# Moving nine entries in the step tables of a fused attention and MLP layer

## The edit

Seven tables change. The fourth output product goes from (7, 2), behind that place's probability products, to (7, 1), ahead of them (VectorE's finish of it goes along). The squares of the last query/key block go from (7, 0) to (8, 0) on ScalarE; the norm products that read them stay at (8, 2). Two query/key turns go from place 4 to place 3 of steps 2 and 4, MLP turn 0 from (6, 4) to (6, 3), MLP turn 23 with its relu from (15, 2) to (15, 1), and one statistic of the layer norm from (10, 1) to (10, 2) on VectorE. XN_AT is only written differently.

```diff
--- before.py
+++ after.py
@@ -111,14 +111,14 @@
              (1, 4): ((2, 1),)}
 TAKE_V_AT = {(0, 3): (0,), (1, 0): (1,), (1, 4): (2, 3)}
 T_AT = {2: (0, 1, 2), 3: (3,)}
-QK_AT = {(2, 4): (0, 0), (3, 0): (0, 1), (3, 3): (1, 0), (4, 0): (1, 1), (4, 4): (2, 0), (5, 0): (2, 1),
+QK_AT = {(2, 3): (0, 0), (3, 0): (0, 1), (3, 3): (1, 0), (4, 0): (1, 1), (4, 3): (2, 0), (5, 0): (2, 1),
          (5, 3): (3, 0), (6, 0): (3, 1)}
 ROTATE_AT = {at: u for at, (u, turn) in QK_AT.items() if turn}
 SUM_QK_AT = {(2, 4): 0, (4, 2): 1, (5, 2): 2, (6, 1): 3}
 PLANE_AT = {(3, 4): 0, (5, 0): 1, (6, 0): 2, (7, 1): 3}
-SQUARE_AT = {(4, 2): 0, (5, 0): 1, (6, 0): 2, (7, 0): 3}
+SQUARE_AT = {(4, 2): 0, (5, 0): 1, (6, 0): 2, (8, 0): 3}
 LOW_QK_AT = {(7, 3): 3}
-O_AT = {(4, 2): 0, (5, 2): 1, (6, 2): 2, (7, 2): 3}
+O_AT = {(4, 2): 0, (5, 2): 1, (6, 2): 2, (7, 1): 3}
 O_FINAL = {(5, 0): 0, (5, 4): 1, (6, 4): 2, (7, 1): 3}
 NORM_AT = 8
 NORM_PAIR = 4 * NORM_AT + 2
@@ -126,10 +126,10 @@
 
 
 
-MLP_AT = {(6, 4): (0,), (7, 0): (1,), (7, 4): (2,), (8, 2): (3, 4), (8, 4): (5,), (9, 2): (6,), (9, 4): (7, 8),
+MLP_AT = {(6, 3): (0,), (7, 0): (1,), (7, 4): (2,), (8, 2): (3, 4), (8, 4): (5,), (9, 2): (6,), (9, 4): (7, 8),
           (10, 1): (9,), (10, 4): (10,), (11, 0): (11,), (11, 1): (12,), (11, 3): (13, 14), (12, 0): (15,),
           (12, 3): (16,), (13, 0): (17,), (13, 3): (18,), (14, 0): (19,), (14, 1): (20,), (14, 4): (21, 22),
-          (15, 2): (23,), (15, 3): (24,), (16, 0): (25,), (16, 3): (26,), (17, 0): (27,), (17, 1): (28,),
+          (15, 1): (23,), (15, 3): (24,), (16, 0): (25,), (16, 3): (26,), (17, 0): (27,), (17, 1): (28,),
           (17, 3): (29,)}
 MLP_FINAL = {(3, 4): (0,), (4, 4): (1,), (7, 3): (2,), (7, 4): (3,), (8, 4): (4,), (9, 3): (5,), (10, 0): (6,),
              (10, 1): (7,), (10, 3): (8,), (10, 4): (9,), (11, 4): (10,), (12, 3): (11,), (13, 0): (12,),
@@ -142,7 +142,7 @@
 
 
 RELU_AT = {(7, 0): (0,), (7, 2): (1,), (8, 2): (2,), (8, 4): (3,), (9, 4): (4,), (10, 2): (5,), (11, 0): (6,),
-           (11, 3): (7,), (12, 3): (8,), (13, 1): (9,), (14, 0): (10,), (14, 4): (11,), (15, 2): (12,),
+           (11, 3): (7,), (12, 3): (8,), (13, 1): (9,), (14, 0): (10,), (14, 4): (11,), (15, 1): (12,),
            (16, 0): (13,), (17, 2): (14,), (17, 4): (15,)}
 RELU_FINAL = {(4, 4): (8,), (5, 0): (9,), (8, 0): (10,), (9, 3): (11,), (10, 2): (12,), (11, 2): (13,), (12, 3): (14,),
               (14, 0): (15,)}
@@ -178,9 +178,9 @@
 SPIKES_FINAL = {(12, 4): 0, (17, 4): 1}
 BIAS_HERE_AT = {(7, 3): (0,), (10, 4): (1,)}
 BIAS_NEXT_AT = {(13, 4): (0,), (16, 1): (1,)}
-STATS_AT = {(10, 1): (0, 1), (10, 2): (2,), (10, 3): (3,), (11, 1): range(4, 7), (11, 4): (7,)}
+STATS_AT = {(10, 1): (0,), (10, 2): (1, 2), (10, 3): (3,), (11, 1): (4, 5, 6), (11, 4): (7,)}
 VAR_AT, ROOT_AT = (11, 4), (12, 0)
-XN_AT = {(16, 2): range(0, 4), (17, 4): range(4, 8)}
+XN_AT = {(16, 2): (0, 1, 2, 3), (17, 4): (4, 5, 6, 7)}
 
 
 
```

## The program it belongs to

```
xn  = layernorm(x)                                  # x: 16 x 1024 x 256, f32
q,k,v = xn Wq^T + bq, xn Wk^T + bk, xn Wv^T + bv    # 16 heads of 16
q,k = rope(q), rope(k)
a   = softmax(causal(q k^T / 4)) v
att = a Wo^T + bo
h   = square(relu(xn W_fc^T))                       # 256 -> 1024
y   = h W_proj^T                                    # 1024 -> 256
mlp = number of spikes of a 5-step threshold neuron driven by y, / 5
out = x + att + mlp
```

## The kernel as it stood

| | |
|---|---|
| median of 3 runs | 2128.23 us (2127.65 to 2129.86) |
| the profiled execution: its time / its span | 2127.47 us / 2125.6 us |
| granted TensorE clock | 0.999 of full speed |
| TensorE matmuls busy | 2088.7 us (98%) |
| ScalarE busy | 1448.5 us (68%) |
| VectorE busy | 1382.0 us (65%) |
| GpSimd busy | 1113.7 us (52%) |
| TensorE idle, waiting for the exponentials | 3.1 us at L1712, 0.9 us at L1729 |
| TensorE idle, waiting for the add into fin | 2.5 us, 13 times |

### Its profile

One profiled execution on the slowest core, in us unless ns is written; L12 is line 12 of the kernel. 1 busy time (PEld: TensorE's weight loads), 2 busy tenths in 40 slices (PEclk: granted clock), 3 DMA queues, 4 the chain that ended last, 5 costly groups with the idle time before them and its releaser, 6 DMA issues.

```text
span 2125.6 us, 67746 instructions
## 1 busy us (share of the span) xinstructions
PE 2088.7 (98%) x25532; PEld 1507.9 (71%) x25532; DVE 1382.0 (65%) x2136; ACT 1448.5 (68%) x1683; POOL 1113.7 (52%) x1070
## 2 busy tenths in 40 slices
PE   7999999999999999999999999999999999999998
PEld 6677776777767677676776767777677776767765
DVE  9576675756657566585666757667575665756645
ACT  4767767676676766767667676776767667676665
POOL 5564564645546455463645636456464554645533
PEclk9999999999999999999999999999999999999999
DMA  7444636455364553635545364453645536455344
GB/s 239 135 125 115 191 87 179 123 142 168 92 192 113 141 166 93 201 107 150 154 101 186 99 178 126 120 183 93 175 123 142 169 91 194 115 137 166 93 121 115
DMA packets 169731, 299.69 MB, mean 141 GB/s; under 512 B 25096, under 2 KB 114888, under 8 KB 157064
## 3 DMA queue, kind: packets, MB, share of 16 engines
q1 hardware_dynamic: 169224, 294.89, 48.2%
q10 hardware_dynamic: 256, 0.92, 0.2%
HBM read 174.63 MB, written 103.25 MB: 131 GB/s over the span
## 4 chain that ended last, share of the span: by engine, by line
PE 91%; ACT 3%; issue 3%; DVE 2%; POOL 1%; DMA 0%; ACTq 0%; SPq 0%; DVEq 0%; POOLq 0%
PE pair L1729 24%; PE pair L1509 18%; PE pair L1500 15%; PE pair L1712 13%; PE pair L1470 8%; PE pair L1418 5%; PE pair L1492 4%; ACT probs L903 3%; PE pair L1436 2%; PE pair L1667 1%; DVE fin L1163 0%; POOL rot L759 0%; PE pair L1740 0%; POOL h_lo L768 0%; DMA sel_in<-in_selectors 0%
## 5 line engine op out<-in xcount | busy, mean ns | idle before, releaser
L903 ACT ACTIVATE probs<-pair 128x1024 f32<-128x1024 f32 x1152 | 1141.1, 1028 | 506.2 <-PE pair L1712 504.3
L768 POOL TENSOR_TENSOR h_lo<-h_sq,h_hi 128x512 fp32r<-128x512 f32 x256 | 408.7, 1597 | 438.3 <-DVE h_hi L1216 436.5
L1509 PE MATMUL pair<-wproj_hi,h_hi 64*128 64x256 f32 x2048 | 588.5, 287 | 0.0
L1509 PE MATMUL pair<-wproj_hi,h_lo 64*128 64x256 f32 x2048 | 572.2, 279 | 0.0
L1509 PE MATMUL pair<-wproj_lo,h_hi 64*128 64x256 f32 x2048 | 571.5, 279 | 0.0
L776 POOL TENSOR_SCALAR_AFFINE_SELECT probs<-probs 128x512 f32<-128x512 f32 x512 | 373.4, 747 | 358.7 <-ACT probs L903 358.7
L1500 PE MATMUL pair<-xT_hi,wfc_hi 64*128 64x256 f32 x2048 | 548.4, 288 | 7.1 <-DVE fin L1163 2.5
L1729 PE MATMUL pair<-probs,v_sb 128*17 128x512 f32 (+3 forms) x6144 | 548.0, 489 | 0.9 <-ACT probs L903 0.9
L1500 PE MATMUL pair<-xT_lo,wfc_hi 64*128 64x256 f32 x2048 | 533.3, 279 | 0.0
L1500 PE MATMUL pair<-xT_hi,wfc_lo 64*128 64x256 f32 x2048 | 532.7, 279 | 0.0
L1712 PE MATMUL pair<-q_ring,k_ring 64*128 64x512 f32 (+3 forms) x3072 | 439.4, 354 | 10.1 <-ACT probs L903 3.1
(11 more groups left out here) (128 smaller groups left out, 2911.4 us busy)
## 6 DMA issues: line engine op xcount, KB each, us to landing
q_ring<-qk_dram SPq DMA_DIRECT2D x384, 128.0 KB
k_ring<-qk_dram SPq DMA_DIRECT2D x378, 128.0 KB
qk_dram<-planes SPq DMA_DIRECT2D x62, 512.0 KB, 3.7
qk_dram<-rot_b SPq DMA_DIRECT2D x62, 512.0 KB, 2.9
xn<-in_x SPq DMA_DIRECT2D x16, 1024.0 KB, 5.7
rs<-in_x SPq DMA_DIRECT2D x64, 256.0 KB, 2.7
acc_dram<-rs SPq DMA_DIRECT2D x64, 256.0 KB, 2.5
fin<-acc_dram SPq DMA_DIRECT2D x64, 256.0 KB, 3.6
```

Source lines behind the costliest of these rows:

```text
L768: pool.tensor_tensor(h_lo[i % HB][:, :], h_sq[i % HB][:, :], h_hi[i % HB][:, :].bitcast(F32), ALU.subtract).then_inc(h_lo_done, 1)
L903: act.activation(probs[BUFFER[n]][:, 2 * pr:2 * pr + 2, :], pair[m % NSLOT][:, :, :], ACT.Exp, scale=SCALE).then_inc(exp_done, 1)
L1509: return pe.matmul(proj_bank[:, t * D:(t + 1) * D], h[rows, a * T2 + t * P:a * T2 + (t + 1) * P], w[rows, f, :], start=i % ITEMS_OF_GROUP ...
```

## Measured

The edit hardly moved the run time (-0.18%).

The changed kernel takes 2124.29 us (median of 12 runs, 2121.49 to 2126.26) against 2128.11 us before (12 runs, 2126.39 to 2129.86): ratio 0.9982, 95% interval 0.9974 to 0.9989, so 2.3 to 5.5 us faster. The profiled execution took 2124.39 us, with a span of 2122.6 us and a granted clock of 0.999. TensorE's idle time behind the add into fin (2.5 us, 13 times, before) is gone; that behind the exponentials at L1712 went from 3.1 to 3.7 us.

The account below looks back on a forecast made before the run. TensorE was taken to bound the kernel, with only its stalls changing. The sum 2128.2 - 5.6 + 3.8 gave about 2126.4 us; the forecast was 2126.0 us, range 2121.0 to 2130.5.

Parts of the forecast that it names:

- TensorE sets the end, and only its stalls count: Whole kernel: TensorE is busy for 2088.7 of 2125.6 us, so the change can only remove or make its stalls.
- The output product ahead of the probability products frees the MLP turn at (7, 4), 0.40 us in 14 intervals: MLP turn at (7, 4): no longer held by VectorE's add, 0.40 us each, 14 times, 5.6 us gained.
- a crowded ScalarE: Steps 5 and 8: score products also wait for exponentials, 0.6 us an interval beyond the sum, giving 2135 us.
- The squares at (8, 0) make the norm products stall for 0.2 to 0.3 us, 15 times: Norm products at (8, 2): wait for squares queued behind the exponential of (8, 0), 3.0 to 4.5 us given back.
- The query/key and MLP turns moved by a place are even: Turns and score products one place away: as many switches as before, inputs ready, no gain or loss.

## Afterwards

### Why the prediction was right in its time and wrong in three of its steps

The prediction gave 2126.0 us (2121.0 to 2130.5); 2124.29 was measured, 3.8 us less than before. The main cause is one that it had put at nothing: three first turns of blocks moved one place earlier, which takes 0.26 of the 0.33 us that a loop interval of 130 us loses. That the time was met is in part luck: the terms that the prediction did count came to under half of what it gave them (0.06 against 0.15 us an interval), and the one left out made up for it.

Places are named (step, place), as in the tables, and a score half is the score products of one place; a block of the query/key projection or the MLP is made in two turns.

**TensorE sets the end, and only its stalls count.** Right. It is busy for 98% of the span before and after, and the difference in the loop lies in a few distances between its score products.

**The output product ahead of the probability products frees the MLP turn at (7, 4), 0.40 us in 14 intervals.** The mechanism was right and the size nearly: the turn starts 0.46 us earlier. That this reaches the end was wrong. With the output product's move alone the loop interval shrank by 0.06 us and the kernel's ratio was 0.9998 (0.9989 to 1.0007). The scores of (8, 1) need the bank whose exponential comes from (7, 4), and that exponential is tied to the scores of (7, 3) through ScalarE: in the changed kernel these end at 1017.87, their exponential starts at 1017.89, the next one at 1018.82, and it takes 1.03 us. With the add's stall in between nobody saw it; without the stall the scores of (8, 1) wait 0.30 us and take 0.10 us longer to their end. With that exponential halved the 0.30 us vanished. The prediction followed TensorE to its next scores, of (8, 0), and did not ask when the second next had its bank; it named waits for exponentials in step 8 only as a risk, from a crowded ScalarE.

**The squares at (8, 0) make the norm products stall for 0.2 to 0.3 us, 15 times.** Wrong in this kernel: with the squares put back at (7, 0) the interval stayed at 129.50 us against 129.49. The arithmetic held (with the exponential halved the norm products do stall, 0.26 us), but it took for granted that the scores of (8, 1) follow those of (8, 0) at once. They come 0.30 us later, so the squares are done in time. Two waits stood one behind the other, and the first hid the second; each term alone was near its size, and their sum, -0.15 us an interval, lay near the measured -0.06 only because the wait that had been missed was like the one that had been counted.

**The query/key and MLP turns moved by a place are even.** Wrong, and this is the step that missed the main cause. A block is made in two turns over the same bank, and the second waits on a semaphore that the first one's last product gives. Before, one score half stood between the two (two products, 0.23 us, at (3, 0); four products at (5, 0) and (7, 0)); after, two. The weight load of the second turn at (3, 0), timeline of the weight loads (start us, length us, idle before and what ended it), before and after:

```profile
981.39 0.19 PEld L1712 LDWEIGHTS pair<-q_ring,k_ring 64*128 64x128 f32 x2
981.85 0.19 PEld L1470 LDWEIGHTS pair<-xT_hi,wqk_hi 64*128 64x128 f32 x2 [0.27 <-PE pair L1470]
```

```profile
980.80 0.58 PEld L1712 LDWEIGHTS pair<-q_ring,k_ring 64*128 64x128 f32 x6
981.30 0.19 PEld L1470 LDWEIGHTS pair<-xT_hi,wqk_hi 64*128 64x128 f32 x2
```

Before, the load stands idle for 0.27 us behind the score half, and the turn starts late with it. After, it goes out while the scores are still loading. At (7, 0), where the change wins most, the idle time is shorter; the same rows there, before and after:

```profile
1011.87 0.31 PEld L1712 LDWEIGHTS pair<-q_ring,k_ring 64*128 64x128 f32 x4
1012.28 0.19 PEld L1500 LDWEIGHTS pair<-xT_hi,wfc_hi 64*128 64x128 f32 x2
```

```profile
1011.19 0.54 PEld L1712 LDWEIGHTS pair<-q_ring,k_ring 64*128 64x128 f32 x6
1011.73 0.19 PEld L1500 LDWEIGHTS pair<-xT_hi,wfc_hi 64*128 64x128 f32 x2
```

Before the change the load starts 0.10 us after the last score load has ended (1012.18); after it, at once (1011.73). At (5, 0) it stood idle for 0.03 us before and not at all after. From (3, 0) to (3, 1), (5, 0) to (5, 1) and (7, 0) to (7, 1) the distances fall by 0.05, 0.04 and 0.12 us, and with step 2 and smaller ones the three moves alone make 0.26 us an interval, ratio 0.9989 (0.9980 to 0.9998). Four other pairs brought closer in the same way cost 0.61 us an interval (2133.47 us). The matmuls' rows show no idle time at these places; the rows of the weight loads do, and the list of waits, which holds idle times above 0.15 us, names only the one at (3, 0). The Trainium skill, page "Perfetto Trace Analysis", section "Tensor Engine Instruction (MATMUL, LD_WEIGHTS)", says that a matmul's reported end is an estimate and that its semaphore goes out only when PSUM has acknowledged all bytes. The trace agrees as far as it goes: the load at 981.85 waited for a product of its own engine while TensorE's matmuls show no idle time.

What stays open: why the two query/key pairs brought closer cost 0.12 to 0.15 us each where the two that the change pulls apart win only 0.04 to 0.05. The idle time of the load does not give it: 0.26 us at (4, 0) and (6, 0) with the pairs brought closer, 0.27 at (3, 0) and 0.03 at (5, 0) before the change. The exposed turn takes nearly the same 1.71 to 1.74 us in all four; the undisturbed one takes 1.59 to 1.61 at (4, 0) and (6, 0) and 1.67 at (3, 0) and (5, 0).

The moves of MLP turn 23, its relu and the statistic were not run alone. The distances in steps 10 and 15 sum to the same within 0.01 us, so they brought nothing that the traces show.

### What to carry to other kernels

When work on one engine is cut into parts that accumulate into the same bank, put enough other work between the parts to cover the way of the first part's semaphore, and read the weight loads' rows to see whether it is covered: here one score half was too little (the load stood idle for 0.27 us behind one of two products, 0.10 or 0.03 behind one of four), and two were enough. Before a removed stall is booked as a gain, follow the next two or three waits behind it with all distances shortened; here the removed stall of 0.46 us stood in front of two others, of 0.30 and 0.26 us, and each showed only when the one ahead of it was gone. Where single runs scatter by 4 us and the change is worth 4, compare the distances between like instructions in one trace, medians over the loop: here they repeated from interval to interval to 0.03 us and said in which step the time went. They say nothing of the time outside the loop.

### What the runs showed of the hardware

A semaphore from TensorE to itself is not free: the load behind it stood idle for 0.27 us with 0.23 us of other products between, and the distance from (3, 0) to (3, 1) was 0.05 us longer than with two score halves between. The distances between TensorE's score products repeat to 0.03 us over the 13 loop intervals, all but the one behind (10, 4), which spreads by 0.1 us, and their medians repeat across kernels that differ elsewhere: that from (7, 4) to (8, 0) is 1.67 us in all six profiled kernels with the output product ahead of the probability products, and 2.12 us in the two that have it behind. A score product right behind a wait of TensorE took 0.49 us to its end where it took 0.39 without one.
